# A transformer block with adaptive normalisation on eight cores: another order of the first stage, the mask of the max pass on VectorE, three banks each for two kinds of scores

## The chip, the cores and the metric

One Trainium2 chip, eight cores, one launch. Cores 0 to 3 compute batch 0, cores 4 to 7 batch 1. Each core holds a quarter of its batch's queries (rows i, i + 4, i + 8, ... for core i of four, 512 rows) and all 2048 keys and values of its batch. The metric is the device time of the slowest core, in microseconds, the median over runs. PE is TensorE, PEld its weight loads, DVE VectorE, ACT ScalarE, POOL GpSimd, SP SyncE, which issues the transfers. The granted clock is the share of TensorE's full speed that the profile shows.

## The reference

```
mod = (silu(c) @ wmod).reshape(2, 6, 1, 1024);  sa, ca, ga, sb, cb, gb = mod's six parts
ga, gb = sign * max(abs, 0.25)
h = layernorm(x) * (1 + ca) + sa
x = x + ga * attention(h)          # x: (2, 2048, 1024)
h = layernorm(x) * (1 + cb) + sb
x = x + gb * ffn(h)                # one 1024x1024 layer, bias, and a LoRA of the rank a gate picks
```

Attention is causal, with 32 query heads and 8 heads of keys and values of 32 columns each; queries and keys are rotated by position; Wq is 1024x1024, Wk and Wv are 1024x256, Wo is 1024x1024; wmod is 1024x6144, 25 MB. All is fp32.

## The kernel before, in words

Products are made of split numbers: a matrix is a high part, rounded by ScalarE to the fp32r type, and a low part, the difference, which VectorE or GpSimd subtracts. A product is then three matmuls (high by high, high by low, low by high).

**The first stage** works in five chunks of 512 rows. Chunk 0 is the core's own rows and gives Q in eight blocks of 128 columns (24 matmuls of 512 columns each, L1303); chunks 1 to 4 are the batch's rows and give two blocks of K (48 matmuls, L1303) and four tiles of V (24 matmuls of 256 columns each, L1320). For each chunk VectorE takes statistics of x (L944), GpSimd the root (L654), VectorE normalises x (L957), TensorE turns 128x128 tiles of it (L1282, 32 of them for eight slices `k`), ScalarE multiplies by 1 + ca and adds sa out of PSUM twice (L761 for the full value `hf`, L762 for the high part), VectorE and GpSimd take low parts in turn. Q and K blocks are rotated on VectorE (`rotate`: L978, L979, L981, L986), split (ScalarE L776, GpSimd L668) and stored to scratch in DRAM; they are reloaded by head group as `qst` and `kst` (L511, L516) in three copies of 32 partitions, so that one matmul with 96 rows makes the three products of a score.

**The modulation** is made on TensorE: wmod comes in 24 pieces of 1 MB (`stage<-in_wmod`), each multiplied by silu(c) (L1263); VectorE copies the row, TensorE turns it, VectorE writes the columns (L936). Eight pieces stand ahead of chunk 0, four follow in every later chunk. They share three buffers with the weights of Q, K and V.

**Attention** goes through eight groups of four heads. In each, 40 steps compute scores of a key tile against up to four query tiles (`scores`, L1363) into two PSUM banks in turn, ScalarE takes the exponent (L861), TensorE multiplies by V (L1377) and by ones for the denominator (L1388), GpSimd adds pairs of exponent tiles (L723). The exponent needs a shift per query, which is the row maximum: while group g is in its steps, the max pass of group g + 1 computes the scores a second time, the other way round (`max_round`, L1337, 40 rounds of up to 512 columns), into a ring of four banks, and VectorE reduces each (`maximum`, L1053). A round that ends on the diagonal, 16 of 40, gets the causal mask by a further matmul (L1341), and a score step on the diagonal too (L1366). A use of the ring waits for the use four before it. After the last round the shifts are turned, split and put into two more rows of `qst` by two transfers (`qst<-shift_row`, L529), for which the group's first score waits. Group 0's maxima and the first steps of group 1's, 51 uses of the ring (`EARLY`), stand ahead of the first score, between products of V of the last chunk.

**The output stage** follows: Wo (in part inside the last group: casts L1096, subtractions L1104), the second normalisation, the FFN and the LoRA.

Every engine follows an order written out in the program; a wait on a semaphore holds up all that stands behind it on the engine. SyncE issues transfers in order too: for Q, `load_piece` (waits until the buffer's last piece is used), `store` (waits for the low part), `load_q`, `load_k`.

```
if r >= RING_BUFS:
    pe.wait_ge(max_taken, r - RING_BUFS + 1)
...
if n >= 2:
    pe.wait_ge(exp_done, n - 1)
```

## Time and profile before

| what | value |
|---|---|
| median of 3 runs | 732.63 us |
| the runs | 732.63, 745.33, 730.24 us |
| span of the profiled execution, slowest core (3) | 731.3 us |
| spans of the cores | 706.1 to 731.3 us |
| instructions of that core | 11023 |
| PE busy | 661.8 us, 90% |
| PEld busy | 428.5 us, 59% |
| DVE busy | 409.6 us, 56% |
| ACT busy | 285.4 us, 39% |
| POOL busy | 265.3 us, 36% |
| DMA | 80.72 MB, mean 110 GB/s |
| chain that ended last | PE 67%, DMA 16%, POOL, DVE and SPq 4% each |

The profile is one execution; its time is the span of the slowest core, 731.3 us, from the first to the last instruction, and no time around it is listed. Busy times are sums over the span and say nothing of what a stage waits for; the chain of waits does: it is followed back from the last instruction, at each step to what released it. In rows, `out<-in` are the program's names, L with a number is the line of the kernel, `x48` a count, and the tile's size stands as partitions x elements.

### The profile page before, as it was taken

What the parts mean: (1) busy time and instruction counts of PE and PEld (TensorE: products, weight loads), DVE (VectorE), ACT (ScalarE), POOL (GpSimd) and SP (SyncE); (2) the same over time, 40 slices, a digit from 0 to 9 for tenths busy, and PEclk for the clock granted to TensorE, in tenths of its full rate; (3) what the DMA queues carried; (4) which work ended last, traced back from release to release, by engine and by line L of the source; (5) the groups of instructions that cost most, each with busy time, mean ns of one, the idle gap of its engine ahead of it and who ended that gap; (6) DMA issues with size and microseconds to landing.
All of it is one profiled execution on the core that took longest, in us unless ns stands there. A gap on an engine that the chain in (4) does not pass through costs nothing.

```text
span 731.3 us, 11023 instructions; the slowest of 8 cores (706.1 to 731.3 us)
## 1 busy us (share of the span) xinstructions
PE 661.8 (90%) x4380; PEld 428.5 (59%) x4380; DVE 409.6 (56%) x753; ACT 285.4 (39%) x528; POOL 265.3 (36%) x157
## 2 busy tenths in 40 slices
PE   0698699869899899899999999999999899979997
PEld 0466477748688677445454545444454455757875
DVE  3326943726345378455757676767676370756442
ACT  1134144151513300354546555555555534343220
POOL 1015725121222140243564646464645545151000
PEclk9999899988878687688899999999999989998999
DMA  8969557749667437101204040404000430850001
GB/s 226 278 215 303 198 191 216 251 116 271 172 187 207 89 96 144 17 1 31 58 6 84 3 87 2 87 2 88 1 3 1 109 139 6 253 159 1 30 31 56
DMA packets 102182, 80.72 MB, mean 110 GB/s; under 512 B 58257, under 2 KB 89361, under 8 KB 101458
## 3 DMA queue, kind: packets, MB, share of 16 engines
q1 hardware_dynamic: 102130, 80.01, 39.8%
q8 instruction: 35, 0.57, 0.4%
q14 instruction: 17, 0.14, 0.1%
HBM read 69.37 MB, written 10.49 MB: 109 GB/s over the span
## 4 chain that ended last, share of the span: by engine, by line
PE 67%; DMA 16%; POOL 4%; DVE 4%; SPq 4%; issue 2%; ACT 2%; DVEq 0%; POOLq 0%
PE ps L1363 14%; PE ps L1377 11%; PE ps L1337 9%; DMA stage<-in_wmod 9%; PE ps L1303 8%; PE ps L1554 8%; PE ps L1388 5%; PE ps L1320 3%; DMA stage_g<-in_wT 3%; PE ps L1263 3%; PE ps L1411 2%; SPq L511 2%; PE ps L1282 2%; DMA stage<-in_wq 2%; POOL w L737 2%
## 5 line engine op out<-in xcount | busy, mean ns | idle before, releaser
L1053 DVE TENSOR_REDUCE maxp<-ps 128x1 f32<-128x512 f32 (+2 forms) x320 | 182.2, 605 | 91.8 <-PE ps L1337 59.2
L861 ACT ACTIVATE probs<-ps 128x512 f32<-128x512 f32 (+1 forms) x320 | 163.9, 535 | 153.8 <-PE ps L1363 75.1
L723 POOL TENSOR_TENSOR probs<-probs,probs 128x1920 f32<-128x1920 f32 (+3 forms) x64 | 151.8, 2377 | 159.0 <-ACT probs L861 148.6
L1363 PE MATMUL ps<-qst,kst 98*128 98x512 f32 (+1 forms) x320 | 141.0, 448 | 3.7 <-DMA qst<-shift_row 2.1
L1337 PE MATMUL ps<-kst,qst 96*128 96x512 f32 (+2 forms) x320 | 130.9, 427 | 1.6 <-DVE maxp L1053 1.3
L1363 PEld LDWEIGHTS ps<-qst,kst 98*128 98x128 f32 x320 | 63.3, 199 | 82.0 <-ACT probs L861 51.8
L1377 PE MATMUL ps<-probs,v 128*32 128x512 f32 (+15 forms) x1024 | 88.5, 419 | 0.0
L1337 PEld LDWEIGHTS ps<-kst,qst 96*128 96x128 f32 x320 | 66.3, 209 | 7.6 <-DVE maxp L1053 5.6
L1263 PE MATMUL ps<-stage,silu 128*32 128x256 f32 x384 | 32.9, 471 | 36.4 <-DMA stage<-in_wmod 36.4
L658 POOL TENSOR_TENSOR hT<-hf,hT 128x512 fp32r<-128x512 f32 x20 | 25.6, 1279 | 87.0 <-ACT hT L762 87.0
L1320 PE MATMUL ps<-wv,hT 128*128 128x256 f32 x384 | 57.1, 308 | 0.0
L1320 PEld LDWEIGHTS ps<-wv,hT 128*128 128x128 f32 x384 | 54.9, 219 | 0.7
L1303 PE MATMUL ps<-hT,wq 128*128 128x512 f32 x192 | 51.6, 426 | 2.0 <-DVE hT L962 1.0
L668 POOL TENSOR_TENSOR qhl<-q,qhl 128x512 fp32r<-128x512 f32 x16 | 21.2, 1322 | 85.6 <-ACT qhl L776 85.6
L776 ACT ACTIVATE qhl<-q 128x512 fp32r<-128x512 f32 x16 | 10.1, 631 | 107.3 <-DVE q L986 107.3
L1411 PE MATMUL ps<-wo,ot 128*128 128x512 f32 x192 | 48.7, 410 | 2.3 <-DVE wo L1104 2.3
L1303 PE MATMUL ps<-hT,wk 128*128 128x512 f32 x192 | 50.1, 424 | 0.6 <-POOL hT L658 0.6
L1554 PE MATMUL ps<-w,hT_g 128*128 128x512 f32 x192 | 48.7, 410 | 0.5 <-DVE hT_g L1193 0.5
L761 ACT ACTIVATE hf<-ps,mod 128x512 f32<-128x512 f32 x40 | 31.5, 788 | 43.5 <-DVE mod L936 29.3
L1303 PEld LDWEIGHTS ps<-hT,wq 128*128 128x128 f32 x192 | 38.8, 207 | 11.0 <-POOL hT L658 1.4
L1303 PEld LDWEIGHTS ps<-hT,wk 128*128 128x128 f32 x192 | 39.7, 210 | 8.9 <-POOL hT L658 1.0
L1388 PE MATMUL ps<-probs,ones 128*32 128x64 f32 (+7 forms) x512 | 44.5, 421 | 0.0
(119 smaller groups left out, 740.4 us busy)
## 6 DMA issues: line engine op xcount, KB each, us to landing
stage<-in_wmod SPq DMA_DIRECT2D x24, 1024.0 KB, 12.1
x<-in_x SPq DMA_DIRECT2D x8, 1024.0 KB, 8.7
qst<-q_scratch SPq DMA_DIRECT2D x96, 64.0 KB, 3.0
kst<-k_scratch SPq DMA_DIRECT2D x21, 256.0 KB, 5.1
stage<-in_wq SPq DMA_DIRECT2D x4, 1024.0 KB, 13.3
q_scratch<-qhl SPq DMA_DIRECT2D x8, 512.0 KB, 3.5
k_scratch<-qhl SPq DMA_DIRECT2D x8, 512.0 KB, 5.2
stage_g<-in_wo SPq DMA_DIRECT2D x8, 512.0 KB, 3.9
```

Of the source, the lines that this page charges most:

```text
L723: nc.gpsimd.tensor_tensor(both, both, probs[second % PB][:, 2 * j + 1:NT, :, :], ALU.add).then_inc(pair_added, 1)
L861: nc.scalar.activation(probs[tile % PB][:, u0:u1, :, :].rearrange("p u h r -> p (u h r)"), s_exp[:, n % 2, 0:(u1 - u0) * P], ACT.Exp, scal ...
L1053: nc.vector.tensor_reduce(maxp[:, g % 2, u, t0 // ROUND_TILES:t0 // ROUND_TILES + 1], s_max[:, r % RING_BUFS, 0:(t1 - t0) * P], AX.X, ALU. ...
L1263: ins = nc.tensor.matmul(mod_ps[c:c + D, :], silu[:, k, :], wm[:, k, :], start=k < 4, stop=k >= KB - 4)
L1303: ins = nc.tensor.matmul(acc[:, u % 4, :], wp, hT[n % 2][:, hs, k, :], start=(k, ws, hs) == (0, 0, 0), stop=(k, ws) == (KB - 1, 1))
L1320: ins = nc.tensor.matmul(acc[:, u % 4, 0:KV], hT[n % 2][:, hs, k, a * P:(a + 1) * P], wv[:, ws, k, :], start=(k, ws, hs) == (0, 0, 0), sto ...
L1337: ins = nc.tensor.matmul(s_max[:, r % RING_BUFS, 0:(t1 - t0) * P], qst[i][0:3 * D, u, :], kst[i][0:3 * D, t0 * P:t1 * P], start=True, stop ...
L1363: ins = nc.tensor.matmul(s_exp[:, n % 2, 0:(u1 - u0) * P], kst[i][0:3 * D + 2, k * P:(k + 1) * P], qst[i][0:3 * D + 2, u0:u1, :], start=Tr ...
L1377: ins = nc.tensor.matmul(o_ps[h * D:(h + 1) * D, k * QU:TOWN], v[:, k, g * D:(g + 1) * D], probs[tile % PB][:, k:NT, h, :], start=k == 0, ...
L1388: ins = nc.tensor.matmul(den_ps[h * D:(h + 1) * D, 2 * j * QU:TOWN], ones[:, :], probs[tile % PB][:, 2 * j:NT, h, :], start=j == 0, stop=j ...
L1411: ins = nc.tensor.matmul(y1[n][:, c, :], ot[:, o_s, k, n * P:(n + 1) * P], wo[k][:, w_s, c * CH:(c + 1) * CH], start=k == first and (o_s, ...
L1554: ins = nc.tensor.matmul(bank, hT_g[:, n % 2, hs, k, :], wp, start=(j, hs, ws) == (0, 0, 0), stop=c0 is None and (j, hs) == (KB - 1, 1))
```

## The change

**The first stage.** The four chunks of the batch's rows come first, the own rows and Q last. In a chunk the products no longer go block by block: the outer loop runs over the eight slices `k` (32 `SLOTS`), and each slot multiplies both K blocks and four V tiles into six banks of their own, with the turns of a slice two slots ahead. The modulation leaves TensorE: the host lays wmod out as transposed blocks, and VectorE multiplies a 128x1024 block by a row of silu(c) that stands in all partitions, with the sum of each row as second result (`mod_block`, 48 of them). The row is made by eight small matmuls of ones by diagonal tiles. Blocks come in pairs of 1 MB: eight pairs ahead of chunk 0's end (the sa and ca parts), twelve in chunks 1 to 3 behind the slots that `LATE_AT` names, with two buffers, and four inside attention (`LATE_STEP`). Normalisation moves to ScalarE for all but chunk 0 (`norm`); K and V weights come in three parts in the order of the rows, Q weights in eight blocks of 512 KB with four buffers. The query products come last, with the 51 early uses of the ring spread over their pieces from the 20th on; SyncE issues the loads of weights, the stores of rotated Q and the reloads of Q and K in one loop over the blocks. The scratch of Q has the layout of `qst`, so a store has four parts and a reload of Q three transfers in place of twelve.

**The mask.** The max pass has no mask matmul. For a round that ends on the diagonal VectorE adds a mask tile and takes the maximum in one instruction, which also writes the sums back to the bank; other rounds are reduced as before. The mask of the score steps stays on TensorE.

**The banks.** The ring of max scores has three banks instead of four, the exponent scores three instead of two until step 290 of 320 (`NARROW`), then two.

```diff
+SLOTS = [(ch, k) for ch in range(NKV) for k in range(KB)]
+OWN_TURNS = (0, 0, 0, 1, 1, 1, 2, 3)
...
+def turns_at(ch, k):
+
+    ahead = ch * KB + k + 2
+    if ahead < len(SLOTS):
+        out = [divmod(ahead, KB)]
+    else:
+        out = []
+    if ch == NKV - 1:
+        out += [(OWN, kk) for kk in range(sum(OWN_TURNS[:k]), sum(OWN_TURNS[:k + 1]))]
+    return out
...
+LATE_AT = {(ch, k): n for ch in (1, 2, 3) for k, n in zip(range(3, KB), (1, 2, 2, 2, 1))}
...
-RING_BUFS = 4
+RING_BUFS = 3
+EXP_BUFS = 3
...
+EARLY_FIRST = 20
...
+LATE_STEP = [NS + 5, NS + 15, NS + 25, NS + 35, 2 * NS + 8, 2 * NS + 18, 3 * NS + 8, 3 * NS + 18]
...
+NARROW = WO_STEP[0] - 2
+
+
+def exp_buf(n):
+
+    return n % EXP_BUFS if n < NARROW else (n - NARROW) % 2
...
+                def load_pair(i):
+                    b, landed = pair_slot(i)
+                    if 4 <= i < LEAD:
+                        sp.wait_ge(mod_done, i - 4 + 1)
+                    elif LEAD <= i < LEAD + LATE_EARLY:
+                        sp.wait_ge(mod_done, i - (4 if i < LEAD + 2 else 2) + 1)
+                    elif i >= LEAD + LATE_EARLY + 2:
+                        sp.wait_ge(mod_done, i - 2 + 1)
+                    sp.dma_start(pair[b][:, :, :], io["wmodT"][i]).then_inc(pair_in[b], 16)
...
+                def load_wq(m):
+                    if m < 2:
+                        sp.wait_ge(mod_done, LEAD)
+                    elif m < WQ_BUFS:
+
+                        sp.wait_ge(tp_done, TURN_NO[NKV - 1, KB - 1] + 1)
+                    else:
+                        sp.wait_ge(acc_done, KV_UNITS + m - WQ_BUFS + 1)
...
+                    else:
+                        for h in range(G):
+                            src = f32(qhl[h * D:(h + 1) * D, i % 2, :, :]).rearrange("d s (u r) -> d (s u) r", r=QU)
+                            dst = QS[m, :, :, :, h * QU:(h + 1) * QU].rearrange("d s u r -> d (s u) r")
+                            sp.dma_start(dst, src).then_inc(q_stored[i % 2], 16)
...
+                def load_q(g):
+
+                    i = rot_no(OWN, g)
+                    sp.wait_ge(q_stored[i % 2], landed_rot(i))
                     for row, part in ((0, 0), (1, 0), (2, 1)):
-                        for h in range(G):
-                            head = (g * G + h) * D
-                            sp.dma_start(f32(qst[g % NST][row * D:(row + 1) * D, :, h * QU:(h + 1) * QU]),
-                                         QS[part, head:head + D, :].rearrange("d (u r) -> d u r", r=QU)).then_inc(landed, 16)
-
-                def load_k(g, cols, landed):
+                        sp.dma_start(f32(qst[g % NST][row * D:(row + 1) * D, :, :]), QS[g, :, part, :, :]).then_inc(loaded[g % NST], 16)
...
+                load_k(0)
+                for m in range(QB):
+                    if m and m + 3 < QB:
+                        load_wq(m + 3)
+                    store(OWN, m)
+                    if m < NST:
+                        load_q(m)
+                        if m:
+                            load_k(m)
+                sp.wait_ge(q_done, NROT)
+                sp.wait_ge(acc_done, NUNIT)
+                for j in range(2):
+                    load_pair(LEAD + LATE_EARLY + j)
...
+                for m in range(QB):
+                    if m == 0:
+                        low_rot(rot_no(NKV - 1, 0))
+                        weight_low(KV_SPLITS + 2)
+                        low_rot(rot_no(NKV - 1, 1))
+                        weight_low(KV_SPLITS + 3)
+                        pool.wait_ge(acc_done, KV_UNITS)
+                        pool.wait_ge(mod_done, LEAD + LATE_EARLY)
+                        pool.wait_ge(wlo_done, KV_SPLITS + WQ_BUFS)
+                        for i in range(NST):
+                            nc.gpsimd.memset(f32(kst[i][3 * D:3 * D + 2, :]), 1.0).then_inc(ones_done, 1)
+                            pool.wait_ge(ones_done, i + 1)
+                        continue
+                    low_rot(rot_no(OWN, m - 1))
+                    if m + 3 < QB:
+                        weight_low(KV_SPLITS + m + 3)
+                low_rot(rot_no(OWN, QB - 1))
...
+                def norm(ch):
+                    act.wait_ge(offset_done, ch + 1)
+                    for a in range(TT):
+                        xa = x[ch % 2][:, a, :]
+                        nc.scalar.activation(xa, xa, ACT.Identity, bias=offset[:, a:a + 1], scale=rstd[:, a:a + 1]).then_inc(xhat_done["act"], 1)
...
+                def mod_block(i, side):
+
+                    b, landed = pair_slot(i)
+                    block = pair_blocks(i)[side]
+                    if side == 0:
+                        dve.wait_ge(pair_in[b], landed)
+                    w_rows = pair[b][:, side, :]
+                    return nc.vector.scalar_tensor_tensor(out=w_rows, in0=w_rows, scalar=1.0, in1=silu_row[:, :], op0=ALU.mult,
+                                                          op1=ALU.mult, accum_out=mod[:, block:block + 1])
...
+                for ch, k in SLOTS[KB:]:
+                    if k == 0:
+                        rotate(ch - 1, 0)
+                    lows(turns_at(ch - 1, KB - 2) + turns_at(ch - 1, KB - 1) if ch == 1 and k == 0 else [])
+                    lows(turns_at(ch, k))
+                    if k == 0:
+                        rotate(ch - 1, 1)
+                    if k in (1, 2):
+                        for a in (2 * k - 2, 2 * k - 1):
+                            ins = sums_of(ch + 1, a)
+                        if k == 2:
+                            stepped(ins)
+                            variance(ch + 1)
...
+                    for _ in range(LATE_AT.get((ch, k), 0)):
+                        mod_late()
+                rotate(NKV - 1, 0)
+                rotate(NKV - 1, 1)
...
-                    nc.vector.tensor_reduce(maxp[:, g % 2, u, t0 // ROUND_TILES:t0 // ROUND_TILES + 1],
-                                            s_max[:, r % RING_BUFS, 0:(t1 - t0) * P], AX.X, ALU.max).then_inc(max_taken, 1)
+                    rows_in = s_max[:, r % RING_BUFS, 0:(t1 - t0) * P]
+                    found = maxp[:, g % 2, u, t0 // ROUND_TILES:t0 // ROUND_TILES + 1]
+                    if t1 <= u:
+                        nc.vector.tensor_reduce(found, rows_in, AX.X, ALU.max).then_inc(max_taken, 1)
+                    else:
+
+                        nc.vector.tensor_tensor_reduce(out=rows_in, in0=rows_in, in1=mask_f[:, CH - (t1 - t0) * P:CH], scale=1.0, scalar=LEAST,
+                                                       op0=ALU.add, op1=ALU.max, accum_out=found).then_inc(max_taken, 1)
...
+                for piece, (m, k) in enumerate(Q_PIECES):
+                    if m and k == 1:
+                        rotate(OWN, m - 1)
+                    for r in early_at(piece):
+                        use_ring(r)
+                rotate(OWN, QB - 1)
                 for n in range(ALL_STEPS):
                     for r in RING_AT.get(n, ()):
                         use_ring(r)
+                    if n in LATE_STEP:
+                        mod_late()
...
-                                           kst[i][0:3 * D, t0 * P:t1 * P], start=True, stop=t1 <= u)
-                    if t1 == u + 1:
-                        end = (t1 - t0) * P
-                        ins = nc.tensor.matmul(s_max[:, r % RING_BUFS, end - P:end], ident_b[:, :], mask[:, 0, :], start=False, stop=True)
+                                           kst[i][0:3 * D, t0 * P:t1 * P], start=True, stop=True)
...
+                    if n >= EXP_BUFS:
+                        pe.wait_ge(exp_done, exp_before(n) + 1)
+                    ins = nc.tensor.matmul(s_exp[exp_buf(n)][:, 0:(u1 - u0) * P], kst[i][0:3 * D + 2, k * P:(k + 1) * P],
...
+                for ch, k in SLOTS:
+                    for turned in turns_at(ch, k):
+                        turn(*turned)
+                    rows_ready(ch, k)
+                    keys_part(ch, 0, k)
+                    if k:
+                        keys_part(ch, 1, k)
+                    for a in range(TT):
+                        values_part(ch, a, k)
+                    if k == 0:
+                        keys_part(ch, 1, k)
+                for piece, (m, k) in enumerate(Q_PIECES):
+                    query_part(m, k)
+                    if piece == EARLY_FIRST:
+                        pe.wait_ge(v_free, NT)
+                        pe.wait_ge(h_hi, len(TURNS))
+                        pe.wait_ge(mask_done, 1)
+                    for r in early_at(piece):
+                        use_ring(r)
```

## Rows read from the trace of the kernel before

**Rows 1.** list of cores: microseconds from first to last instruction, mean granted TensorE clock

```profile
core 0: 719.3 us, clock 0.958
...
core 3: 731.3 us, clock 0.911
```

**Rows 2.** core 0's attention (us, busy PE, PEld, DVE, ACT, POOL, clock, DMA share)

```profile
289.00:606.50 317.50, 312.40 (x2403) 153.48 (x2403) 199.63 (x331) 170.69 (x341) 170.11 (x77) 0.98 0.19 40
```

**Rows 3.** the same view of one attention group on core 3

```profile
388.00:426.10 38.10, 38.08 (x309) 18.51 (x313) 26.77 (x48) 21.52 (x44) 21.45 (x10) 1.00 0.23 44
```

**Rows 4.** steps of the chain of waits, core 3 (start, duration, what)

```profile
148.03 11.96 DMA stage<-in_wmod
...
163.83 12.08 PE ps L1303 x48
175.91 6.40 PE ps L1320 x48
...
189.60 11.37 DMA stage<-in_wmod
...
291.43 4.82 DMA qst<-shift_row
```

**Rows 5.** what the DMA moved in the page's 40 slices (18.3 us each)

```profile
GB/s 226 278 215 303 198 191 216 251 116 271 172 187 207 89 96 144 17 1 31 58 6 84 3 87 2 87 2 88 1 3 1 109 139 6 253 159 1 30 31 56
```

**Rows 6.** groups of instructions, core 3: busy us, mean ns | idle before, releaser

```profile
L761 ACT ACTIVATE hf<-ps,mod 128x512 f32<-128x512 f32 x40 | 31.5, 788 | 43.5 <-DVE mod L936 29.3 <-PE ps L1282 14.2
...
L944 DVE BATCH_NORM_STATS2 stats<-x 128x6 f32<-128x512 f32 x40 | 24.7, 679 | 25.3 <-DMA x<-in_x 19.0 <-DMA x<-in_x_own 6.2
L1282 PEld LDWEIGHTS ps<-ident,x 128*128 128x128 f32 x160 | 21.5, 166 | 28.3 <-issue 15.3 <-DVE x L957 7.1 <-ACT hT L762 6.0
...
L668 POOL TENSOR_TENSOR qhl<-q,qhl 128x512 fp32r<-128x512 f32 x16 | 21.2, 1322 | 85.6 <-ACT qhl L776 85.6
...
L770 ACT ACTIVATE wq<-stage 128x1024 fp32r<-128x1024 f32 x8 | 8.2, 1058 | 20.1 <-DMA stage<-in_wq 20.1
...
L654 POOL TENSOR_TENSOR rstd<-var,minus_half 128x4 f32<-128x4 f32 x5 | 5.5, 1103 | 16.2 <-DVE var L952 16.2
...
L699 POOL MEMSET kst<- 2x2048 f32 x3 | 5.4, 1801 | 0.2
```

**Rows 7.** instructions in order of time, core 3, VectorE beside GpSimd (start, duration)

```profile
590.34 1.22 DVE L1104 TENSOR_TENSOR wo<-stage_g,wo 128x1024 fp32r<-128x1024 f32 x1
...
591.77 4.02 POOL L723 TENSOR_TENSOR probs<-probs,probs 128x1664 f32<-128x1664 f32 x1 [9.31 <-ACT probs L861]
...
592.20 4.67 DVE L1104 TENSOR_TENSOR wo<-stage_g,wo 128x1024 fp32r<-128x1024 f32 x1
```

**Rows 8.** DMA issues: count, KB each, median us from issue to landing

```profile
q_scratch<-qhl SPq DMA_DIRECT2D x8, 512.0 KB, 3.5
...
stage_g<-in_wo SPq DMA_DIRECT2D x8, 512.0 KB, 3.9
...
stage<-in_wk SPq DMA_DIRECT2D x1, 1024.0 KB, 6.1
```

**Rows 9.** instructions in order of time, VectorE of core 0: one rotation

```profile
248.60 0.74 DVE L978 STREAM_SHUFFLE swp<-ps 128x512 f32<-128x512 f32 x1
249.23 0.67 DVE L979 TENSOR_TENSOR xcos<-ps,rope 128x512 f32<-128x512 f32 x1
...
250.54 0.69 DVE L986 TENSOR_TENSOR q<-xcos,xsin 128x512 f32<-128x512 f32 x1
```

**Rows 10.** SyncE's queue on core 3: one group's three K transfers

```profile
289.25 1.52 SPq L516 DMA_DIRECT2D kst<-k_scratch  x3
```

**Rows 11.** TensorE of core 3 in attention, in order of time (ends overlap)

```profile
436.29 0.23 PE L1366 MATMUL ps<-mask,ident_b 128*128 128x128 bf16 x1
...
436.64 0.40 PE L1363 MATMUL ps<-qst,kst 98*128 98x512 f32 x1
```

**Rows 12.** waits of four groups, core 3, 388 to 540: total us, times, longest

```profile
PEld ps L1363 <- ACT probs L861: 24.6, 52, 0.8
```

901 lines of the change are left out of this document (415 added, 486 removed).

## The prediction

> **What bounds the kernel now.** I read the list of cores first [rows 1]: the profile is that of core 3, the slowest at 731.3 us; core 0 does the same work in 719.3 us at a higher granted clock, so 12 us of the metric are clock. Its time is built from core 0 below, which is less disturbed. Second, its busy times by stage, cut at the first exponent score and at the last product with V [rows 2]: 317.5 us of attention; the cuts leave 289.0 us of projections before it and 112.8 us of output behind. Third, one attention group in steady state [rows 3]: 38.1 us with TensorE busy for 38.08, VectorE for 26.77, ScalarE for 21.52 and GpSimd for 21.45, at full clock (2.4 GHz). So attention goes at TensorE's pace, and what it issues there counts nearly in full. Fourth, the chain of waits in the projections [rows 4]: in every chunk TensorE does its 48 K products in 12.08 us and two halves of V products of 6.40 us, and before that stands a modulation piece of 1 MB that takes 11.96 or 11.37 us to come; from one such piece to the next are 41.6 us (148.03 to 189.60). The projections are bound by transfers and hand-offs, not by any engine.
>
> **Part 1, the lead: about 79 us.** The change multiplies the modulation on VectorE: 48 blocks of 128x1024, each one fused multiply with its sum; 32 go two by two in pairs of 1 MB after the lead, 16 stand ahead of chunk 0. TensorE's modulation products, their row copies and turns go. Before chunk 0 can end, these must land: x of chunk 0 and of chunk 1 (2.1 MB each), eight pairs (8.4), the K and V weights (2.1), 14.7 MB in all. The first four slices move 226, 278, 215 and 303 GB/s [rows 5], mean 255, so 58 us, with 2 to begin 60. Behind the last pair follows, in this order and on one engine after the other: its two blocks (3 us with the sum's small add), the two modulating copies on ScalarE (0.79 each), the low part on GpSimd (1.3), the root (1.10) and the new small product (0.5, estimate), the normalisation of chunk 1, which moves from VectorE to ScalarE (four 1024-wide passes of 1.06) [rows 6]. Only then does TensorE turn chunk 1's first block, and that turn stands in its queue ahead of chunk 0's last two slices, so it idles some 12 us there; two slots (each an eighth of a chunk's 24.9 us of products, and a turn) are 3.4 us each, with the last copies of V 7.5. Sum: 60 + 3 + 1.6 + 1.3 + 1.6 + 4.2 + 7.5, about 79 us.
>
> **Part 2, chunks 1 to 3: 37 us each.** A block's price is not in the trace. The nearest rows are subtractions of the same shape on VectorE [rows 7]: 1.22 us alone, 4.67 us where GpSimd was adding two SBUF tiles for 4.02 us at that time; below 1.22 nothing excludes a gain but nothing suggests one. I take 1.2, since GpSimd is busy for 21.45 of 38.1 us in attention and for less here. TensorE needs 12.1 + 12.8 + 4.3 (32 turns at 21.5 / 160, the busy time of their weight loads [rows 6]) = 29 us a chunk. VectorE sets more: count from the end of its second rotation. Eight statistics of 0.68 [rows 6], two low parts and the variance end at 9.5; root and product 11; ScalarE's normalisation 15.3; it stands ahead of the modulating copies of block 6, done at 16.9; VectorE waits for them (its low part is queued ahead of the blocks), 17.6; the second block of the first pair ends at 18.8. Only now may SyncE load the third pair, into the same buffer: 1 MB took 6.1 us where little else moved [rows 8], so 24.9; VectorE uses up the second pair and waits. Its last blocks end at 31.4 (24.9 + 4 x 1.2 + a low part 0.7 + about 1 for the fourth pair), and two rotations of 2.6 (248.60 to 251.23) [rows 9] with a low part between give 37. TensorE waits for the first of them, as each accumulator has one bank per chunk. So a chunk falls from 41.6 to 37 and no more: the wait for a transfer is replaced by a loop of VectorE, GpSimd, ScalarE and SyncE. Chunk 1 adds 6 at its start, chunk 3 takes 38 as eight turns of the own rows come in: 79 + 6 + 37 + 37 + 38 = 197 us until the query products.
>
> **Part 3, the query stage: 113 us.** It holds 192 products (48 us at the pace of rows 4) and 51 uses of the max ring, but a round trip through SyncE sets it. The queue of SyncE is: load the weights of block m+3, store block m, and for m below 3 wait for that store and reload Q and K. GpSimd takes the low part of weights m+3 before the low part of rotation m. So each load waits for the store before it, and each store for the load. First term: two K rotations, two weight low parts (2.5, twice the 512-wide row), three fills of 1.80 and the first Q rotation end at 16.5; store 2.5 to issue in four parts and 3.5 to land, Q reload 1.5: 24.5. A link of m = 1 or 2: load 0.4 + 3.9, ScalarE 1.06, GpSimd 2.5 + 1.3, store 2.5 + 3.5 [rows 6, 8], two reloads of three transfers at 1.52 each [rows 10], hand-offs 0.6: 18.8. Link 3 without landing and reloads: 12. The last weights: 7.8. That is 24.5 + 37.6 + 12 + 7.8 = 82 us until the last product may start. Then the rotations wait for their stores (7 us), eight products with ten rounds 8.5, the last rotation 2.6, its halves 2, its store 2.5; behind it SyncE issues two pairs and the shift rows, which land behind these 2.1 MB, 8 us (4.82 today, behind smaller loads) [rows 4]: 113. In the kernel before, the query products lie under the lead's loads. First score at 197 + 113 = 310, against 289.0.
>
> **Part 4, attention: 317.5 becomes 307.5.** A mask costs TensorE what it delays: from its start at 436.29 to the second product after it at 436.64 are 0.35 us for the mask and one 512-wide product [rows 11], against 0.25 for such a product alone (12.08 / 48): 0.10 us. The 16 per group taken away by 7 groups are 112, 11 us; at the low end nothing, if another wait takes their place. The third exponent bank: weight loads of the scores wait 24.6 us for exponents in four groups [rows 12], 6 a group, but under products, as TensorE has 0.02 us of 38.10 without one. That bounds it at 0 to 6 a group; I take 0.4, near the hidden end, 3 us. Against it stand eight blocks in VectorE's queue ahead of max rounds, with a ring of three: none if GpSimd is idle at each, 8 x 3.45 = 28 if each meets an addition as at 592.20; I take 0.5 each, 4, as three rounds may wait in the ring. The fused add-and-max reads one bank and one SBUF tile and writes the bank: from no dearer than the reduction to twice as dear; I take no dearer, as the rotation's first product (bank and SBUF, 512 wide) takes 0.67 [rows 9]. Twice dear adds 5 us of VectorE to a group (16 rounds of 320 columns on average), 32 of 37, hidden on average, some 10 us over all where rounds bunch. Output is unchanged: 112.8.
>
> **Sum.** 310 + 307.5 + 112.8 = 730 us, on a core like core 0. The 12 us of core 3's clock should shrink, since the first stage waits on no product; I add none. The profile's 731.3 us of span stands beside runs of 730.24 and 732.63, so no correction is made. About 2% of 732.63, 14.7 us, is what this measurement can tell from no change: 718 to 747.3 counts as none.
>
> **The rivals.** (a) Faster: the hand-offs overlap more than counted, and the work of the engines paces the stage. Chunks then take 33, the query stage 28 until its first max round (24.5 above, and the reload's landing), 51 of VectorE (51 uses at the 26.77 / 41 of rows 3, and seven rotations) and 10 of last stores, 89: 79 + 6 + 33 + 33 + 35 + 89 = 275, 695 us in all. For it: ScalarE and GpSimd have slack, and all loads are larger runs than today's. Against it: the orders in the queues are strict, and each link has a row. It decides from 12 us saved.
>
> (b) Slower: a block costs 2.3 us instead of 1.2, on VectorE ahead of the rotations. 24 blocks x 1.1 less the 2 to 3 us a chunk that the pair's wait hides is 18, the lead gets 2, attention 4 to 5: 755 us. It ends past 747 from about 2.0 us a block. For it: rows 7 show such a two-tile operation held up; a block also returns its sum. Against it: alone it took 1.22. The Trainium skill, "Vector Engine (DVE) Microarchitecture Reference", section "7. Points that are easy to get wrong", says that this fused form with two SBUF sources that are not bf16 runs at half its rate; the blocks have two such sources. No row shows it at this length. By that rule the sum would be this rival's.
>
> (c) The mask goes, but attention doesn't move, because ScalarE's exponents take TensorE's place: 730 + 11 = 741, still no change. Against it: 21.52 of 38.1 us.
>
> **How the numbers follow.** No measurable change, 0.42; (a) and parts of it, 0.36; (b) and slow add-and-max together, 0.22. (c) lies in the first. Faster by over 2% 0.36, within 0.42, slower 0.22. The range of 8 in 10 reaches from just under (a), 690, to past (b), 760; the likeliest case alone spans 715 to 745.
>
> **What would show it.** First exponent score near 310 (275 would be (a)); VectorE waiting on ScalarE's copies and on pairs in each chunk; TensorE idle before late query products, with weights released by GpSimd; groups of 36 us in attention; blocks of 1.2 us (2.3 would be (b)). The prediction fails if SyncE's round trips cost less than their rows, or if blocks or the fused reduction have another price.

## The result and the profile after

The changed kernel took 782.43 us (median of 4 runs, 776.63 to 793.12), the kernel before, beside it, 738.75: ratio 1.0653, interval 1.0561 to 1.0745. It is slower by 6.5%; the forecast was no change. Runs with disturbed cores are left out of every ratio here; the medians are over all runs.

Two lines of the list of cores:

```profile
core 0: 765.6 us, clock 0.891
core 1: 780.7 us, clock 0.884
```

The profile's slices of the slowest core, 1 (40 of 19.5 us): TensorE's busy share and granted clock in tenths:

```profile
PE   1765949579729655399898987679999989998997
...
PEclk9986998978978977599797898859999999998999
```

Every core's mean clock is lower than before [rows 1], and it falls again and again inside attention too (from slice 17 on, up to slice 27), where a steady group had 1.00 before [rows 3]. Core 0, on which the forecast was built, by stage (columns as in [rows 2]; the four chunks, the query stage, then attention's second to seventh group, each from its first exponent score to the next group's):

```profile
0.00:76.30 76.30, 41.94 (x202) 35.10 (x203) 48.44 (x87) 26.87 (x36) 31.93 (x31) 0.89 0.85 273
76.30:108.30 32.00, 27.08 (x178) 24.02 (x177) 21.95 (x35) 20.18 (x30) 15.83 (x10) 1.00 0.29 88
108.30:145.50 37.20, 28.71 (x178) 25.72 (x177) 25.01 (x45) 18.40 (x27) 12.35 (x10) 0.91 0.64 208
145.50:199.40 53.90, 34.84 (x202) 30.43 (x200) 33.56 (x60) 26.99 (x40) 14.06 (x12) 0.81 0.54 185
199.40:319.60 120.20, 67.38 (x243) 51.91 (x244) 56.48 (x123) 11.87 (x16) 32.60 (x19) 0.77 0.52 123
...
357.60:401.90 44.30, 41.03 (x294) 19.22 (x290) 34.77 (x71) 21.32 (x43) 22.38 (x10) 0.88 0.23 60
401.90:448.10 46.20, 43.32 (x290) 20.00 (x290) 32.84 (x67) 21.52 (x43) 21.40 (x10) 0.82 0.21 53
448.10:495.40 47.30, 40.15 (x290) 18.96 (x290) 38.66 (x76) 21.29 (x43) 21.37 (x10) 0.89 0.18 40
495.40:538.50 43.10, 39.78 (x290) 18.56 (x290) 27.21 (x63) 21.39 (x43) 21.41 (x10) 0.92 0.33 39
538.50:574.50 36.00, 36.00 (x290) 17.53 (x290) 27.09 (x63) 21.12 (x43) 21.46 (x10) 1.00 0.19 45
574.50:608.70 34.20, 34.09 (x280) 16.28 (x280) 21.95 (x46) 20.90 (x43) 20.02 (x9) 1.00 0.04 13
```

The sixth group, with neither blocks nor anything of theirs in it, takes 36.0 us (38.1 before [rows 3]): masks and banks give what the forecast said. The three groups with blocks take 44.3 to 47.3, though TensorE has no more products in them: 41.03 busy us for 294 instructions, where 290 take 36.00 at full clock. First score at 319.6 (289.0 before), attention 337.8 (317.5), output 108.1 (112.8). As means over the eight cores: first score 290.3 before and 321.6 after, attention 318.5 and 337.8, output 110.5 and 109.4.

What happens in such a group, in order of time on core 0: GpSimd's pair addition, a block of VectorE that starts inside it, TensorE's next max round, and a block that starts outside additions.

```profile
370.88 3.75 POOL L798 TENSOR_TENSOR probs<-probs,probs 128x1664 f32<-128x1664 f32 x1 [1.57 <-ACT probs L945]
...
372.09 3.63 DVE L1020 SCALAR_TENSOR_TENSOR pair<-pair,silu_row 128x1024 f32<-128x1024 f32 x1
...
377.19 0.80 PE L1429 MATMUL ps<-kst,qst 96*128 96x512 f32 x1 [2.68 <-DVE maxp L1147]
...
388.12 1.22 DVE L1020 SCALAR_TENSOR_TENSOR pair<-pair,silu_row 128x1024 f32<-128x1024 f32 x1
```

The block ends at 375.72, 1.09 after the addition (374.63): it waited for that and then did its own work. Behind it in VectorE's queue are the reductions, so TensorE waits 2.68 us for a bank of the ring. The same stretch in slices of 2 us:

```profile
372.00:374.00 2.00, 2.00 (x16) 0.87 (x14) 2.00 (x2) 1.11 (x2) 2.00 (x1) 1.00 0.00 0
374.00:376.00 2.00, 0.51 (x4) 0.22 (x2) 2.00 (x3) 1.09 (x2) 0.64 (x1) 1.00 0.00 0
376.00:378.00 2.00, 0.81 (x2) 0.72 (x3) 1.99 (x5) 0.00 (x0) 0.00 (x0) 0.65 0.00 0
378.00:380.00 2.00, 2.00 (x10) 0.32 (x9) 1.38 (x2) 0.60 (x1) 0.00 (x0) 0.50 0.00 0
...
386.00:388.00 2.00, 2.00 (x11) 1.19 (x15) 1.14 (x2) 1.16 (x3) 0.00 (x0) 0.79 0.00 0
388.00:390.00 2.00, 2.00 (x15) 0.80 (x7) 2.00 (x6) 1.18 (x4) 0.80 (x1) 1.00 0.00 0
```

Column 8, the clock, goes from 1.00 to 0.50 (2.4 to 1.2 GHz) in the idle stretch and is back only near 387. Ten us at half speed lose 5, twice the stall itself: 36.0 + 2.7 + 5 is 43.7, and the group took 44.3. In the next group the stall is of 2.88 us and the half clock lasts from 414 to 431.

The fourth group stalls twice: 2.88 us behind a block of 4.25 us that starts in an addition (then half clock for 3.4 us), and 4.28 us behind something that is no block. Five steps after the last block VectorE finishes the modulation with nine small operations of 128x8 (1 added to one part, the limit on the gates). Such an operation takes 0.17 us while GpSimd does nothing; three start while GpSimd works on two SBUF tiles, and end with it (1.95, 1.20 and 2.61 us). Two of the three, beside one that runs free:

```profile
473.37 1.95 DVE L1129 TENSOR_SCALAR mod<-mod 128x8 f32<-128x8 f32 x1
...
476.86 0.17 DVE L1136 SCALAR_TENSOR_TENSOR mod<-e_c,c_t 128x8 f32<-128x8 f32 x1
477.03 2.61 POOL L798 TENSOR_TENSOR probs<-probs,probs 128x1152 f32<-128x1152 f32 x1 [0.51 <-ACT probs L945]
477.06 2.61 DVE L1133 TENSOR_SCALAR e_c<-mod 128x8 f32<-128x8 f32 x1
...
480.92 0.80 PE L1429 MATMUL ps<-kst,qst 96*128 96x512 f32 x1 [4.28 <-DVE maxp L1147]
```

The clock is at 0.50 from 479 to 485.8. The stall of 4.28 us stands on each of the eight cores; with the half clock behind it, it makes some 6.7 of the 11.3 us that this group takes over a plain one (4.28, and half of the 4.9 us of work at half clock).

The query stage, as the chain of waits on core 1 has it (one round trip of SyncE), and the end of that stage:

```profile
229.83 5.75 DMA wq_full<-in_wq
235.60 1.07 ACT wq L850
...
236.74 2.38 POOL wq L736
239.11 1.25 POOL qhl L741
...
242.40 4.67 DMA q_scratch<-qhl
...
249.76 7.71 DMA wq_full<-in_wq
...
317.68 6.73 DMA qst<-shift_row
```

From load to load are 19.9 us, with the links named in the forecast, in that order.

### The profile page after: what moved, and what is told of

Same layout as the page of the kernel before. It is cut to its first block, busy times and chain, and to the rows that moved or that the text cites. A ratio compares the mean times of both kernels' runs of the same rounds, so it can differ in the third digit from the quotient of the medians.

```text
span 780.7 us, 9870 instructions; the slowest of 8 cores (756.6 to 780.7 us)
## 1 busy us (share of the span) xinstructions
PE 618.1 (79%) x3788; PEld 402.3 (52%) x3788; DVE 470.9 (60%) x928; ACT 303.9 (39%) x549; POOL 295.1 (38%) x167
## 4 chain that ended last, share of the span: by engine, by line
PE 49%; DMA 18%; DVE 15%; POOL 6%; ACT 5%; SPq 3%; issue 3%; DVEq 0%; POOLq 0%
PE ps L1452 11%; PE ps L1466 9%; PE ps L1429 8%; PE ps L1601 7%; DMA pair<-in_wmodT 7%; DVE pair L1020 6%; PE ps L1477 4%; DMA wq_full<-in_wq 3%; DMA qst<-shift_row 3%; PE ps L1386 2%; ACT x L841 2%; PE ps L1398 2%; PE ps L1501 2%; DMA stage_g<-in_wT 2%; DMA q_scratch<-qhl 2%
## 5 line engine op out<-in xcount | busy, mean ns | idle before, releaser
L945 ACT ACTIVATE probs<-ps 128x512 f32<-128x512 f32 (+1 forms) x320 | 160.6, 533 | 190.9 <-PE ps L1455 98.9
L1147 DVE TENSOR_REDUCE maxp<-ps 128x1 f32<-128x512 f32 x192 | 127.7, 683 | 91.3 <-PE ps L1429 90.4
L1429 PEld LDWEIGHTS ps<-kst,qst 96*128 96x128 f32 x320 | 67.7, 214 | 48.2 <-DVE maxp L1147 18.2
L1466 PE MATMUL ps<-probs,v 128*32 128x512 f32 (+15 forms) x1024 | 91.6, 432 | 0.3 <-ACT probs L945 0.2
L1020 DVE SCALAR_TENSOR_TENSOR pair<-pair,silu_row 128x1024 f32<-128x1024 f32 x48 | 83.0, 1752 | 12.4 <-DMA pair<-in_wmodT 12.3
L1150 DVE CUSTOM_DVE_ANT_0 ps<-ps,mask_f 128x128 f32<-128x128 f32 (+3 forms) x128 | 62.4, 495 | 42.8 <-PE ps L1429 42.2
L1386 PE MATMUL ps<-hT,wk 128*128 128x512 f32 x192 | 59.8, 448 | 26.3 <-DVE xcos L1076 17.2
L1416 PE MATMUL ps<-hT,wq 128*128 128x512 f32 x192 | 60.6, 449 | 16.2 <-POOL wq L736 12.4
L726 POOL TENSOR_TENSOR hT<-h_full,hT 128x512 fp32r<-128x512 f32 x24 | 36.8, 1532 | 68.5 <-ACT h_full L835 68.5
L1372 PE MATMUL ps<-ident,x 128*128 128x128 f32 x160 | 29.1, 304 | 33.8 <-ACT x L841 17.7
L1386 PEld LDWEIGHTS ps<-hT,wk 128*128 128x128 f32 x192 | 37.5, 212 | 34.8 <-issue 17.6
L834 ACT ACTIVATE hT<-ps,mod 128x512 fp32r<-128x512 f32 x40 | 31.1, 777 | 57.3 <-PE ps L1372 35.6
## 6 DMA issues: line engine op xcount, KB each, us to landing
x<-in_x SPq DMA_DIRECT2D x16, 512.0 KB, 13.1
```

Source lines behind the costliest of these rows:

```text
L945: nc.scalar.activation(probs[tile % PB][:, u0:u1, :, :].rearrange("p u h r -> p (u h r)"), s_exp[exp_buf(n)][:, 0:(u1 - u0) * P], ACT.Exp, ...
L1020: return nc.vector.scalar_tensor_tensor(out=w_rows, in0=w_rows, scalar=1.0, in1=silu_row[:, :], op0=ALU.mult, op1=ALU.mult, accum_out=mod[ ...
L1147: nc.vector.tensor_reduce(found, rows_in, AX.X, ALU.max).then_inc(max_taken, 1)
L1386: ins = nc.tensor.matmul(acc_of(ch, m), wk[:, ws, k, m * P:(m + 1) * P], hT[ch % 2][:, hs, k, :], start=(k, ws, hs) == (0, 0, 0), stop=(k, ...
L1416: ins = nc.tensor.matmul(acc_of(OWN, m), wq[m % WQ_BUFS][:, ws, k, :], hT[OWN % 2][:, hs, k, :], start=(k, ws, hs) == (0, 0, 0), stop=(k, ...
L1429: ins = nc.tensor.matmul(s_max[:, r % RING_BUFS, 0:(t1 - t0) * P], qst[i][0:3 * D, u, :], kst[i][0:3 * D, t0 * P:t1 * P], start=True, stop ...
```

## The experiments

Ratios are to the kernel before, run on the same chip. Times of different chips are not compared: the kernel before took 738.75 us beside the changed kernel, and medians of 726.94 to 729.58 on the chips of these runs. Stage times are means over the eight cores of the profiled execution, where no core is named; of the changed kernel: first score 321.6, groups 37.6, 43.7, 44.2, 49.3, 44.5, 36.0, 34.2, 48.2.

**The blocks at other steps.**

```diff
-LATE_STEP = [NS + 5, NS + 15, NS + 25, NS + 35, 2 * NS + 8, 2 * NS + 18, 3 * NS + 8, 3 * NS + 18]
+LATE_STEP = [NS + 5, NS + 25, 2 * NS + 5, 2 * NS + 18, 2 * NS + 25, 3 * NS + 5, 3 * NS + 18, 3 * NS + 25]
```

> The changed kernel with the eight blocks inside attention at other steps, those of each group where blocks took 1.2 us in the profile (5, 18 and 25 of 40) and no block at steps 8, 15 or 35, where they took 2.2 to 4.2; nothing is left out. Theory of the met addition: all blocks near 1.2 us, second and third group at 36 to 38, the fourth at 40 for the finishing operations; 760 us, 754 to 767. Rival (eight blocks cost by their mere number, or by their transfers): under 6 us gained, 776 to 782.

Ratio 1.036 (1.0293 to 1.0428), 750.74 us. The groups fell to 36.7, 36.7 and 39.4, attention from 337.8 to 310.3. The finishing operations hang on the last block's step in the program and moved with it, from step 23 to step 30 of the fourth group; there they met no addition, 0.16 to 0.17 us each. So the fourth group's fall belongs to both. Second and third group of core 0:

```profile
354.60:391.30 36.70, 36.27 (x293) 17.47 (x289) 29.61 (x68) 21.13 (x43) 21.88 (x11) 1.00 0.24 60
391.30:428.00 36.70, 36.24 (x294) 17.51 (x290) 30.58 (x70) 21.12 (x43) 21.91 (x10) 1.00 0.29 79
```

The third group now has three blocks where it had two, and takes 9.5 us less on this core. The number of blocks isn't the price; it is what they meet. At these steps they took 1.2 to 1.7 us each, and on a core without other delays the three groups take 2.9 us in all over plain ones (36.7, 36.7, 37.5).

**The blocks one column wide.**

```diff
-                    w_rows = pair[b][:, side, :]
+                    width = 1 if i >= LEAD + LATE_EARLY else C
+                    w_rows = pair[b][:, side, 0:width]
...
```

> The changed kernel with its last eight modulation blocks (gb and half of the FFN's other parts, those inside attention) one column wide instead of 1024: the sums of these columns are left out, their transfers, waits and places in the queue stay. Theory (a block that meets a GpSimd addition holds VectorE 2.2 to 4.2 us, the ring of three runs empty, TensorE idles 2 to 3 us and is then granted half its clock for some 5 to 16 us): the groups with blocks (44.3, 46.2, 47.3 us on core 0) fall to 36 to 38, the third to some 40 because the short finishing operations on the modulation stay; the fifth (43.1, no blocks in it) stays. Time 757 us, 752 to 763, from 782. Rival (the pairs' transfers or the fused reduction hold attention up, not the blocks): groups stay above 43, time over 775.

Ratio 1.0562 (1.0503 to 1.0622), 766.32 us: with a thousandth of the arithmetic it is slower than with the whole of it at better steps. The forecast of 757 missed, since it took the blocks' own work for the price of the meeting. The second and third group fell only to 40.1 and 40.0; the fourth, with the finishing operations still at their old step and a stall of 4.0 to 4.3 us behind them on every core, stayed at 49.5. Core 0, an addition and a one-column block in it:

```profile
376.03 3.75 POOL L798 TENSOR_TENSOR probs<-probs,probs 128x1664 f32<-128x1664 f32 x1 [1.57 <-ACT probs L945]
...
377.23 2.56 DVE L1021 SCALAR_TENSOR_TENSOR pair<-pair,silu_row 128x1 f32<-128x1 f32 x1
...
390.88 0.15 DVE L1021 SCALAR_TENSOR_TENSOR pair<-pair,silu_row 128x1 f32<-128x1 f32 x1
```

Alone it takes 0.15 us; in the addition 2.56, until 379.79, when the addition ends (379.78). So VectorE stands still until GpSimd is done, for the small block as for the whole one. The Trainium skill, "SBUF — State Buffer", section "Who interferes with whom", says that a VectorE instruction with two SBUF inputs contends with a GpSimd instruction that reads SBUF, that the ports they share are an exclusive lock, and that the order of issue, not the shape, decides who waits. By that rule a block that starts inside an addition should wait it out whatever its width, and the trace agrees (2.56 us for one of 0.15).

**Four ring banks, two exponent banks.**

```diff
-RING_BUFS = 3
-EXP_BUFS = 3
+RING_BUFS = 4
+EXP_BUFS = 2
...
-        s_max = ps[:, 5:8, :]
+        s_max = ps[:, 4:8, :]
```

> The changed kernel with four banks for max scores and two for exponent scores, as before the change. Theory of the met addition: a fourth bank covers one more round, under 1 us of an idle stretch of 2 to 3 us, so most stretches stay and TensorE still loses its clock: 775 us, 768 to 782; plain groups 36.0 to 36.6. Rival (the ring of three is the fault, the blocks would be harmless with four): groups with blocks at 38, 755 us.

Ratio 1.0647 (1.0594 to 1.0699), as the changed kernel's. The second and third group fell to 41.4 and 40.6, the fourth stayed at 50.5, and plain groups rose to 36.9. Over a plain group of the same kernel the second and third take 4.5 and 3.7 us, about half of the 7.7 and 8.2 with three banks. So the shorter ring is a part of the cause: a fourth bank shortens the stalls (on core 0 the first from 2.68 to 1.90 us, that of the finishing operations from 4.28 to 3.44) but does not end them, and with two exponent banks a plain group takes 0.9 us more.

**SyncE's order in the query stage.**

```diff
-                    if m and m + 3 < QB:
-                        load_wq(m + 3)
+                    if m + 4 < QB:
+                        load_wq(m + 4)
                     store(OWN, m)
-                    if m < NST:
-                        load_q(m)
-                        if m:
-                            load_k(m)
+                    if m == 0:
+                        load_q(0)
+                    if m in (4, 5):
+                        load_q(m - 3)
+                        load_k(m - 3)
```

> The changed kernel with another order of SyncE's queue in the query stage: in the turn of block m it loads the weights of m+4, not m+3, ahead of the store of m, and reloads Q and K of the second and third group behind the stores of blocks 4 and 5, not 1 and 2. Theory (the round trip load, split, rotation's low part, store, next load sets this stage, at 15 to 20 us a link): first exponent score some 15 to 22 us earlier than 319.6 on core 0, time 763 us, 758 to 769. Rival (VectorE's 51 rounds and seven rotations, or TensorE, set it anyway): under 5 us earlier, 777 or more.

Ratio 1.0419 (1.0369 to 1.0468), 755.12 us. First score at 298.6, 23.0 us earlier; from the first early round to the last query product are 50.5 us instead of 72.4. The round trip set this stage: the edit touches SyncE's order alone.

**The mask alone, on the kernel before.**

```diff
...
-                                           kst[i][0:3 * D, t0 * P:t1 * P], start=True, stop=t1 <= u)
-                    if t1 == u + 1:
-                        end = (t1 - t0) * P
-                        ins = nc.tensor.matmul(s_max[:, r % RING_BUFS, end - P:end], ident_b[:, :], mask[:, 0, :], start=False, stop=True)
+                                           kst[i][0:3 * D, t0 * P:t1 * P], start=True, stop=True)
...
+                        nc.vector.tensor_tensor_reduce(out=rows_in, in0=rows_in, in1=mask_f[:, CH - (t1 - t0) * P:CH], scale=1.0, scalar=LEAST,
+                                                       op0=ALU.add, op1=ALU.max, accum_out=found).then_inc(max_taken, 1)
```

> The kernel before with one part of the change: the mask of the max pass added by VectorE in the fused add-and-max, ring of four banks and two exponent banks as before, first stage as before. Theory (16 mask products a group cost TensorE 0.08 to 0.10 us each, and the fused operation is no dearer than the reduction): steady groups from 38.2 to 36.9 us as in the plain groups of the run with four and two banks, 9 to 10 us over all, ratio 0.987 (0.982 to 0.992). Rival (the fused operation is dearer on VectorE and takes the place of TensorE as the bound): groups at 38.2 or more, ratio 1.00 or above.

Ratio 0.9787 (0.968 to 0.9895), 715.89 us; steady groups 37.0, 1.1 less than 38.1. The gain of the whole is larger than 7 times that; the interval is wide and holds the forecast.

**The banks alone, on the kernel before.**

```diff
-RING_BUFS = 4
+RING_BUFS = 3
+EXP_BUFS = 3
...
-        s_max = ps[:, 4:8, :]
+        s_max = ps[:, 5:8, :]
...
```

> The kernel before with the other part alone: three PSUM banks each for max and exponent scores instead of four and two, mask still by TensorE. Theory (the third exponent bank saves some 0.4 to 1 us a group of waits for exponents, and a ring of three loses nothing while no long VectorE instruction stands in it): groups at 37.2 to 37.8 us, ratio 0.991 to 0.997. Rival (the fourth ring bank was needed, as a round's place comes free later): groups above 38.2, ratio over 1.00.

Ratio 0.9886 (0.9834 to 0.9938), 721.18 us; steady groups 37.5, 0.6 less than 38.1.

**Both, on the kernel before** (the two edits together).

> The kernel before with both parts, fused mask and three banks each, and the first stage left as it was. Theory (the gain of attention is real and independent of the first stage): steady groups 36.0 us, the seventh 34.2, as in the plain groups of the changed kernel, 15 to 17 us over all, ratio 0.978 (0.972 to 0.984). Rival (the plain groups are short for another reason, their transfers or the clock): groups at 37 or more, ratio over 0.985.

Ratio 0.9684 (0.9578 to 0.979), 713.67 us: the one kernel here that is faster than the kernel before by more than 2% with its whole interval; from the mask alone its interval does not part it. Steady groups 36.0, the seventh 34.2, as in the changed kernel. One steady group of core 0 in these three kernels, mask, banks, both:

```profile
363.80:400.80 37.00, 36.84 (x294) 17.63 (x290) 27.31 (x64) 21.39 (x43) 21.44 (x10) 1.00 0.23 44
```

```profile
364.10:401.60 37.50, 37.50 (x310) 18.45 (x306) 26.59 (x47) 21.35 (x43) 21.44 (x10) 1.00 0.23 44
```

```profile
367.60:403.50 35.90, 35.90 (x293) 17.47 (x289) 27.02 (x63) 21.08 (x43) 21.42 (x10) 1.00 0.24 46
```

TensorE loses 16 instructions with the mask (310 to 294), VectorE works 0.5 us more a group than with the mask on TensorE [rows 3], and the two gains add up and a little more (1.1 and 0.6; together 2.1).

**Both repairs on the changed kernel** (the blocks' steps and SyncE's order).

> The changed kernel with both repairs: the eight blocks at steps clear of GpSimd's additions, and SyncE's other order in the query stage; nothing is left out. Theory (the two losses are independent): first exponent score near 299 us, attention near 310, 718 us as a mean over cores, ratio to the kernel before 0.995 (0.985 to 1.005). Rival (an earlier query stage moves the steps against GpSimd, or the clock takes the gain back): first score or attention longer by 10 us, ratio 1.01 or more.

Ratio 1.0096 (1.0035 to 1.0156), 732.23 us; first score 301.1, attention 310.1: both gains stand, though the ratio came out above the 0.995 forecast. The fourth and fifth group stay at 40.1 as means, with 52.5 in the fourth on core 1.

**The gates' stores in runs.**

```diff
-                            sp.dma_start(GATES[gi, :].rearrange("(k p) -> p k", p=P),
-                                         mod[:, first:first + KB], allow_slow_non_contiguous=True).then_inc(gates_out, 16)
+                            sp.dma_start(GATES[gi, :].rearrange("(p k) -> p k", p=P),
+                                         mod[:, first:first + KB]).then_inc(gates_out, 16)
```

> The kernel with both repairs, and the two stores of the gates (8 KB) written in runs of eight numbers a partition instead of single numbers; the gates' columns so come back in another order. Theory (2048 single writes hold up what stands behind them, on all cores: the next group's shift rows and SyncE's queue, up to 17 us on the slowest core): the fourth and fifth group fall from means of 40.1 and 40.1 to 37 to 38 and 36 to 37, and no core has a group of over 45; 724 us where the kernel with both repairs has 732, ratio 1.000 (0.99 to 1.005). Rival (those groups are long for the finishing operations and Q and K reloads): means stay at 40, ratio 1.01.

Ratio 0.9974 (0.9927 to 1.0021), 720.67 us. The gates come back in another order here, so the run shows a time and not the block's result. On every one of the eight cores the fourth group is 37.5 and the fifth 36.0; on core 0:

```profile
412.80:450.30 37.50, 36.82 (x294) 17.60 (x290) 31.66 (x78) 21.20 (x43) 21.91 (x10) 1.00 0.21 49
450.30:486.20 35.90, 35.90 (x293) 17.46 (x289) 27.07 (x63) 21.12 (x43) 21.47 (x10) 1.00 0.20 46
```

So 8 KB written number by number cost up to 15 us on a core, 6.7 us of attention as a mean (310.1 to 303.4) and, by the two ratios, about 9 us of the metric. In the changed kernel this stood in the chain of core 1, between the fourth group's end and the fifth's first score:

```profile
495.47 17.39 DMA qst<-shift_row
```

Its two shift rows, 8 KB each, were issued from 494.91 on, and core 1's own gates stand behind them in SyncE's queue, at 500.57. So what held them up was not of their own core. That it was the other cores' stores is inferred from this experiment, in which all the stores change at once; each core's times count from its own first instruction, so no trace here shows which came first.

**The gates' stores in the last group, on the kernel before with mask and banks.**

```diff
-                    if g == 0:
+                    if g == HKV - 1:
                         sp.wait_ge(mod_final, 2)
-                        sp.wait_ge(scores_ready, NS // 4)
+                        sp.wait_ge(scores_ready, (HKV - 1) * NS + NS // 4)
```

> The kernel before with fused mask and three banks each, and the gates' stores in the last group instead of the first. Theory (the stores lengthen group 0, 34 to 41 us by core, through its shift rows and reloads; in the last group only loads of Wo stand behind them): group 0 at 34 to 36 on all cores, last group 48 to 51, ratio 0.965 against 0.968 without. Rival (the loads of Wo are delayed as much): last group over 51, ratio 0.970 or more.

Ratio 1.0043 (0.9984 to 1.0102), 730.26 us: a loss against 0.9684. Group 0 fell to 36.0, but the last group rose from 48.2 to 67.2. The waits of core 0 in that group say why:

```profile
DVE wo L1116 <- DMA stage_g<-in_wo: 29.6, 2, 29.4
DVE wo L1124 <- ACT wo L853: 24.4, 1, 24.4
PEld ps L1429 <- DVE wo L1124: 19.5, 1, 19.5
```

VectorE waited 29.4 us for one of the loads of Wo, which were issued right behind the single writes. These writes have to stand where nothing behind them is soon wanted.

**The own rows' turns later**, on both repairs.

```diff
-OWN_TURNS = (0, 0, 0, 1, 1, 1, 2, 3)
+OWN_TURNS = (0, 0, 0, 0, 0, 2, 3, 3)
```

> The kernel with both repairs, and the turns of the own rows in chunk 3 behind slots 5, 6 and 7 (2, 3, 3 of them) instead of slots 3 to 7. Theory (in chunk 3 TensorE idles 4.9 and three times 0.6 us in front of these turns for their normalisation, then goes on at half clock; that is why the chunk takes 50 us against the forecast 38): the chunk ends 4 to 8 us earlier and the first score with it, at 295 as a mean; ratio 1.000 (0.995 to 1.008). Rival (the last two rotations and the pairs' loop set the chunk's end): under 2 us, or the turns now hold up the first query products and it is a loss.

Ratio 1.0022 (0.9971 to 1.0073), not separated from the two repairs. Chunk 3 took 49.7 us instead of 51.0; the gap to the first query product fell from 3.4 to 1.0, and the first score came at 296.6 instead of 301.1. The theory falls for the chunk itself: TensorE's wait for the turns was not what made it long. What was won was mostly won behind it.

**The first pairs behind the shift rows**, on the kernel just named.

```diff
-                for j in range(2):
-                    load_pair(LEAD + LATE_EARLY + j)
-
                 for g in range(HKV):
                     shift_rows(g)
+                    if g == 0:
+                        for j in range(2):
+                            load_pair(LEAD + LATE_EARLY + j)
```

> The kernel with both repairs and the later own turns, and the first two pairs of attention's blocks issued behind the shift rows of group 0 instead of ahead of them (2 MB); nothing is left out. Theory (the shift rows land behind these 2 MB: 17.4 us stand between the last query product and the first score): 9 to 11 us there, first score at 288 to 291 as a mean, attention as with the two repairs, ratio 0.992 (0.985 to 1.000). Rival (the last rounds, the last rotation's store and the reload of Q take these 17 us): under 2 us gained, ratio 1.00.

Ratio 0.9946 (0.9892 to 1.0), 722.23 us. From the last early round to the first score are 11.1 us instead of 17.4, first score at 289.6, as in the kernel before (290.3). So the whole new first stage, repaired, brings the first score no earlier than the old one.

## Why the prediction was wrong, point by point

The numbers are those of core 0, as in the forecast, where no other core is named: 730 forecast, 765.6 measured. The slowest core, 1, came another 15.1 us behind, 13.1 of them in its fourth group (60.4 against 47.3 us); the forecast let this distance shrink from 12.

**Lead, 79 us: 76.3.** The time is near; that its parts are right is not shown (16 blocks took 1.7 us each as a mean here, and the DMA moved 273 GB/s, not 255).

**Chunks, 43, 37 and 38 us: 32.0, 37.2 and 50.0.** With the lead the sum, 197, came out at 195.5, but that is luck: chunk 1 took 11 less than forecast (it lost none of the 6 us added for its start), chunk 3 took 12 more, at a mean clock of 0.81. What sets chunk 3 stays open: the own turns don't (the experiment on them), and its chain on core 1 ends with a wait of 5.97 us for the last pair. The price of a block that meets nothing was right, 1.22 us as the median in the chunks on every core. The mean there is 1.55, though: of the 48 blocks of core 0, 19 took over 1.3 us, and each of these ran beside a subtraction or addition of GpSimd. Rival (b)'s mechanism, a block dear by itself, fell: the rule of the Trainium skill ("Vector Engine (DVE) Microarchitecture Reference", section "7. Points that are easy to get wrong") would have had it near 2.3, and here a block alone takes as long as the plain subtraction of this shape, 1.22 [rows 7]. Where the measurement and the page differ, the measurement decides. That the time lies on (b)'s side, and past its 755, has another cause, in attention.

**Query stage, 113 us: 124.1.** The mechanism was right, and the order of SyncE's queue showed it by 23 us. Two terms were too small: on core 1 three of the four loads of weights take 5.8 to 7.9 us to come, not the 3.9 of a lone load [rows 8], so that a link is 19.9 or 20.0, not 18.8, and the last one 15.4, not 12; and 17.7 us, not 15, stand between the last product and the first score.

**Attention, 307.5 us: 337.8. This is the step that failed**, by 30 of the 36 us missed. In it masks, banks and the fused operation were right: plain groups of 36.0, as forecast; the fused operation takes what the reduction takes, and 0.14 us for its result:

```profile
L1147 DVE TENSOR_REDUCE maxp<-ps 128x1 f32<-128x512 f32 x192 | 127.7, 683 | 80.9 <-PE ps L1429 76.6 <-issue 3.2
...
L1150 DVE CUSTOM_DVE_ANT_0 ps<-ps,mask_f 128x512 f32<-128x512 f32 x32 | 22.1, 690 | 19.2 <-PE ps L1429 19.0 <-issue 0.2
...
L1150 DVE DVE_READ_ACCUMULATOR2_ANT maxp<- 128x1 f32 x128 | 17.9, 140 | 0.0
```

What failed is the sentence "I take 0.5 each, 4, as three rounds may wait in the ring". Four of the eight blocks met an addition (2.2 to 4.25 us each), and the three groups with blocks cost 8.3, 10.2 and 11.3 us over a plain one, 29.8 in all where 4 were forecast. Some 6.7 of that belong to the finishing operations, which the forecast put at nothing; so the blocks cost some 23 us, within the upper bound of 28 that the forecast gave, but by another way. The bound counted the hold of VectorE, 3.45 us for each of eight. Measured, three of the four that met an addition stalled TensorE for 2.68 to 2.88 us (the fourth, of 2.18, for 0.59), and TensorE then lost its clock for 3.4, 10 and 17 us, which no term of the forecast held. [Rows 7] showed the meeting, and [rows 3] showed no slack in TensorE; put together they would have said that no stall of this length can hide.

**Another step that was not costed at all:** the gates' stores move from the first group to the fourth's end. Group 0 fell from 42.4 to 38.0, the fifth rose to 43.1 (60.4 for the fourth on core 1, the slowest). As means group 0 gained 4.7 us, and in the kernel with both repairs the stores cost attention 6.7; of the metric they cost about 9.

**Output, 112.8: 108.1.** Nothing was forecast to change; the means over all cores are 110.5 and 109.4.

**The other rivals.** (a) put the first score at 275; it came at 319.6, and with SyncE's other order at 298.6 as a mean. (c) fell: plain groups did move. The 5 us a group for a fused operation twice as dear were too few by the forecast's own row: 16 rounds of 320 columns, at 0.67 us for 512, are 6.7. Nothing hung on it.

## What to carry to other kernels

Count a new instruction on an engine not by its duration but by what it may have to wait for, and look at where in the period it falls: the same eight blocks, with the small operations behind them, cost 27.5 us more at bad steps than at good ones, and making the blocks tiny won only about a third of that (attention 327.7 against 337.8). Where TensorE runs without a gap, a stall costs more than its length when the clock goes with it: here 1.6 to 3.5 times as much. When a change has several parts, run each part on the old kernel: here two of them are worth 3% and the third takes away more than that.

## What the runs showed of the hardware

- A VectorE instruction with two SBUF inputs that starts while GpSimd adds two SBUF tiles stands still to the end of that addition, then does its own work: 2.56 us for one of 0.15, 3.63 for one of 1.22. So did the small TENSOR_SCALARs of 128x8, which read one SBUF tile: 1.95 and 2.61 us for 0.17. The reductions and the fused add-and-max, which read PSUM and at most one SBUF tile, kept their 0.68 and 0.69 us as means, though GpSimd is busy for 45 to 60% of each group.
- After stalls of 2.7 to 4.3 us in the changed kernel TensorE's granted clock was 0.50, for 3.4, 6.8, 10 and 17 us in the four cases on core 0, though TensorE had work in most of that time. How long it lasts is not explained by any run here, and a stall need not bring it: with one-column blocks a stall of 1.81 us in the third group of core 0 left the clock at 1.00, one of 1.61 in the second did not.
- 8 KB stored as single 4-byte numbers held up other transfers: with them, shift rows took 17.4 us on core 1, and in another place VectorE waited 29.4 us for a load of Wo. In runs of 32 bytes they held up neither the fourth nor the fifth group on any core.
